# Transposes of x1 placed between the offset matmuls of another group, with a padded stationary operand

**Profile.** One profiled execution on the slowest core, in us unless ns is written; L12 is line 12 of the kernel. 1 busy time (PEld: TensorE's weight loads), 2 busy tenths in 40 slices (PEclk: granted clock), 3 DMA queues, 4 the chain that ended last, 5 costly groups with the idle time before them and its releaser, 6 DMA issues.

```text
span 679.5 us, 13868 instructions; the slowest of 8 cores (674.2 to 679.5 us)
## 1 busy us (share of the span) xinstructions
PE 620.4 (91%) x4848; PEld 593.2 (87%) x4848; DVE 458.8 (68%) x1008; ACT 450.3 (66%) x977; POOL 408.7 (60%) x469
## 2 busy tenths in 40 slices
PE   2719898999889999999899999999889999999898
PEld 1219898999889999899889999899889999899887
DVE  7831466678765577678775577678765577688775
ACT  8406776578766766588766676688766666388453
POOL 1220599656366599556375599466375699466354
PEclk9958999999999999999999999999999999999999
DMA  8928700100087600100087600100087300000023
GB/s 227 239 61 142 164 1 1 49 26 2 1 233 219 183 29 1 50 26 1 4 257 209 195 2 1 50 25 2 25 242 214 98 1 1 1 1 2 1 109 137
DMA packets 40252, 54.93 MB, mean 81 GB/s; under 512 B 17766, under 2 KB 29760, under 8 KB 39728
## 3 DMA queue, kind: packets, MB, share of 16 engines
q1 hardware_dynamic: 40064, 51.16, 26.8%
q10 hardware_dynamic: 120, 2.89, 1.8%
HBM read 37.11 MB, written 16.93 MB: 80 GB/s over the span
## 4 chain that ended last, share of the span: by engine, by line
PE 73%; DVE 8%; POOL 7%; DMA 6%; issue 3%; ACT 3%; SPq 0%; DVEq 0%; POOLq 0%; ACTq 0%
PE ps L944 11%; PE ps L787 8%; PE ps L868 6%; PE ps L869 5%; PE ps L870 5%; PE ps L829 5%; PE ps L834 4%; POOL x L515 4%; PE ps L830 4%; PE ps L831 4%; PE ps L853 4%; PE ps L919 3%; DMA kdram<-z 3%; PE ps L815 3%; PE ps L806 3%
## 5 line engine op out<-in xcount | busy, mean ns | idle before, releaser
L515 POOL TENSOR_TENSOR x<-x,turn 100x322 f32<-100x322 f32 x128 | 159.2, 1266 | 19.3 <-DVE turn L1242 18.7
L494 POOL TENSOR_TENSOR gates<-G,gates 64x256 fp32r<-64x256 f32 x168 | 119.6, 712 | 82.9 <-ACT gates L607 75.9
L541 POOL TENSOR_TENSOR parts<-turn,parts 128x400 fp32r<-128x400 f32 (+1 forms) x84 | 85.5, 1019 | 66.2 <-ACT parts L696 65.0
L1242 DVE TENSOR_TENSOR turn<-ps,turn 100x322 f32<-100x322 f32 x128 | 63.1, 494 | 62.1 <-ACT turn L616 61.8
L616 ACT ACTIVATE turn<-ps 100x322 f32<-100x322 f32 x128 | 56.3, 441 | 66.9 <-PE ps L834 66.3
L868 PE MATMUL ps<-gates,parts 128*100 128x256 f32 x324 | 95.3, 294 | 1.6 <-DVE x L1300 1.0
L869 PE MATMUL ps<-gates,parts 128*100 128x256 f32 x324 | 90.9, 280 | 0.0
L870 PE MATMUL ps<-gates,parts 128*100 128x256 f32 x324 | 90.5, 279 | 0.0
L787 PE MATMUL ps<-toep,xring 128*100 128x128 f32 x542 | 70.6, 283 | 20.6 <-DMA toep<-kdram 17.2
L829 PE MATMUL ps<-Wh,parts 128*100 128x322 f32 x256 | 83.7, 327 | 1.3 <-DVE turn L1242 0.8
L787 PEld LDWEIGHTS ps<-toep,xring 128*100 128x100 f32 x542 | 64.7, 175 | 22.1 <-issue 19.6
(11 more groups left out here) (154 smaller groups left out, 1568.4 us busy)
## 6 DMA issues: line engine op xcount, KB each, us to landing
out_dram<-turn SPq DMA_DIRECT2D x80, 200.0 KB, 2.7
xring<-in_xc_dram SPq DMA_DIRECT2D x30, 400.0 KB, 5.2
x<-in_xt_dram SPq DMA_DIRECT2D x60, 192.0 KB
x<-in_xt_dram ACTq DMA_DIRECT2D x1, 2712.0 KB
toep<-kdram SPq DMA_DIRECT2D x8, 224.0 KB, 6.8
xring<-in_xc_dram SPq DMA_DIRECT2D x7, 200.0 KB, 5.7
G<-in_xc_dram SPq DMA_DIRECT2D x1, 1400.0 KB, 30.1
turn<-in_xc_dram SPq DMA_DIRECT2D x1, 1250.0 KB, 32.5
```

Of the source, the lines that this page charges most:

```text
L494: pool.tensor_tensor(gates[r, GL + at:GL + at + n, r], G[r, GP * g:GP * g + n, :], gates[r, GH + at:GH + at + n, r].bitcast(F32), ALU.subt ...
L515: pool.tensor_tensor(dst, dst, glu[s % 2][0:TK].rearrange("p c f -> p f c"), ALU.add).then_inc(residual_added, 1)
L541: pool.tensor_tensor(vl[:, g % VSLOTS, 0:n, :], vw[:, g % 2, 0:n, :], vh[:, g % VSLOTS, 0:n, :].bitcast(F32), ALU.subtract).then_inc(v_low ...
```

**Timings so far.**

- measured time, median of 2 runs: 680.93 us
- profiled execution: its time, its span: 681.33 us, 679.5 us
- TensorE busy (matmuls): 620.4 us, 91% of the span
- VectorE busy: 458.8 us, 68%
- ScalarE busy: 450.3 us, 66%
- GpSimd busy: 408.7 us, 60%
- share of TensorE in the chain that ended last: 73%
- mean granted TensorE clock of the cores: 0.98 to 0.99

**Reference program.**

```python
y = _s4d(u, ...)                                  # a convolution along frequencies, GELU, a mixing matmul, GLU
x = y.reshape(b, t, c, f).transpose(0, 2, 3, 1) + x             # this sum is x1 below
g = jax.nn.sigmoid(_conv2d(_layernorm(x, w0, b0), Wg, bg, 0))   # 1x1 convolution over channels
x = _conv2d(x, Wi, bi, 0)                                       # 1x1 convolution over channels
y = _conv2d(_layernorm(x * g, w1, b1), Wc, bc, 1)               # 3x1 convolution
```

**Patch.** In the steady loop the four transposes of group k + 1 stood ahead of the products of group k. Now the transposes of group k + 2 stand among the offset matmuls of group k, one ahead of each. The transposes of group 3 move in the same way among the offsets of group 0. `Lt` gets 128 columns in place of 100, of which the last 28 hold zeros, and the offset matmuls write 128 PSUM partitions in place of 100.

```diff
-        Lt = sb("Lt", [P, 4, TK], BF16)
+        Lt = sb("Lt", [P, 4, P], BF16)
...
+                def x1_pair(g, i):
+                    f = 2 * (GP * g + i)
+                    ins = pe.transpose(ps[:, g % 2, TK * i:TK * i + TK], xf[0:TK, C * f:C * f + P], ident[0:TK, 0:TK])
+                    if i == pairs_of(g) - 1:
+                        ins.then_inc(x1_transposed, 1)
+
                 def x1_channels(g):
                     if g >= 2:
                         pe.wait_ge(x1_low_ready, NG * j + g - 1)
                     for i in range(pairs_of(g)):
-                        f = 2 * (GP * g + i)
-                        ins = pe.transpose(ps[:, g % 2, TK * i:TK * i + TK], xf[0:TK, C * f:C * f + P], ident[0:TK, 0:TK])
-                    ins.then_inc(x1_transposed, 1)
+                        x1_pair(g, i)
...
-                def rank_one(k):
+                def offsets_and_channels(k, g):
+
+                    if g < NG:
+                        pe.wait_ge(x1_low_ready, NG * j + g - 1)
+                    step = 0
                     for i in range(0, pairs_of(k), 2):
                         n = min(2, pairs_of(k) - i)
-                        o = ps[0:TK, 4 + 2 * (k % 2) + i // 2, :].rearrange("p (i m c) -> p i m c", i=2, m=2)
+                        o = ps[:, 4 + 2 * (k % 2) + i // 2, :].rearrange("p (i m c) -> p i m c", i=2, m=2)
                         at = GP * P * (k // 4) + P * i
+                        if g < NG and step < pairs_of(g):
+                            x1_pair(g, step)
                         pe.matmul(o[:, 0:n, 0, :], Lt[:, k % 4, :], Rg[:, at:at + P * n],
                                   start=False, stop=False, skip_group_check=True)
+                        if g < NG and step + 1 < pairs_of(g):
+                            x1_pair(g, step + 1)
                         ins = pe.matmul(o[:, 0:n, 1, :], Lt[:, 0, :], Rw[:, 0:P * n],
                                         start=False, stop=True, skip_group_check=True)
+                        step += 2
                     ins.then_inc(gate_offsets_added, 1)
...
-                rank_one(0)
-                rank_one(1)
+                offsets_and_channels(0, 3)
+                offsets_and_channels(1, NG)
                 early_units(LN1_UNITS[1], LN1_UNITS[2])
                 for k in range(2, NG):
-                    if k + 1 < NG:
-                        x1_channels(k + 1)
                     gate_products(k)
-                    rank_one(k)
+                    offsets_and_channels(k, k + 2)
...
+            dve.memset(Lt[:, :, TK:], 0.0).then_inc(vector_setup_done, 1)
+            dve.memset(ps[96:P, 4:8, :], 0.0).then_inc(vector_setup_done, 1)
...
-                dve.tensor_copy(Lt[:, :, :].rearrange("p q t -> p (q t)"), ps[:, 1, 0:2 * TK].bitcast(BF16))\
+                dve.tensor_copy(Lt[:, :, 0:TK], ps[:, 1, 0:2 * TK].bitcast(BF16).rearrange("p (q t) -> p q t", q=4))\
                    .then_inc(factors_ready, 1)
```

More of the change, by code:

```diff
@@ L996, in _ @@
             dve.memset(zero[:, :], 0.0).then_inc(zero_set, 1)
+            dve.memset(Lt[:, :, TK:], 0.0).then_inc(vector_setup_done, 1)
+            dve.memset(ps[96:P, 4:8, :], 0.0).then_inc(vector_setup_done, 1)
+            done[0] += 2
             dve.memset(ms[:, :], 0.0).then_inc(out_evacuated, PRESET)
```

**Effect.** The kernel needs nearly the same time, 0.36% less.

The changed kernel takes 678.97 us against 681.05 us for the kernel before, measured together; the ratio is 0.9964, with a 95% interval of 0.9954 to 0.9974. That is about 2.45 us less (0.0036 x 681).

A forecast was written before the change was run, and what follows sets the result against it. The prediction took TensorE, busy for 91% of the span, to bound the gating stage's steady loop. Its only gain was a shorter wait, 76 x 0.07 or 5 us: 680.9 - 5 = 676 us, range 668 to 683 us.

The forecast's parts named there:

- No weight load to hide: Gating steady loop: an fp32 transpose holds the array about 0.085 us whatever follows, so interleaving and padding gain nothing.
- The wait: Gating steady loop: products wait less for VectorE's multiply, which comes up to 0.2 us earlier; 76 x 0.07 is 5 us.
- The start of the stage: Gating stage ahead of the steady loop over groups 2 to 20: the prediction gave no term for it.
- A cost for each switch between fp32 transpose and bf16 matmul: Interleaved pairs in gating: 0.03 us for each of 304 pairs, 9 us, time 690 us; no chance of its own.
- A gain of 0.04 us a pair from transposes whose loads hide behind an offset: Interleaved pairs in gating: 12 us gained, with the wait 664 us; chance 0.09 for faster by over 2%.

**Why the prediction was wrong: right in its mechanism, twice too large in its size.**

**The main cause.** The change gains 2.45 us because TensorE's products wait less for VectorE's gating multiply, which frees the PSUM banks that they write. Before, the weight load of a group's first product followed that multiply's end by 0.12 us (0.11 to 0.13) in each of the groups 3 to 19 of chunk 0, and over groups 4 to 18 it came 0.08 us on the mean after the last transpose had started. In the changed kernel it comes 0.035 us on the mean after the start of the last offset, so part of the wait is left. With TensorE's order left as it was, and ScalarE taking the sigmoid and VectorE the multiply ahead of the x1 copies, the kernel took 675.83 us against 682.16 us, 0.9907 of the kernel before: the wait alone, wholly removed, is worth some 6.3 us. The prediction called TensorE the bound, busy for 91% of the span; but a steady group took 2.27 us, and 2.20 us with TensorE's order the same and the wait removed, so the loop through ScalarE and VectorE set the pace.

**No weight load to hide: right.** The prediction held that an fp32 transpose keeps the array for about 0.085 us whatever follows, so that putting it beside an offset hides nothing. In the changed kernel a transpose and an offset take 0.20 us together, where they took 0.087 + 0.11 apart. With the padding alone undone the bf16 weight load grew from 98-99 to 125-127 ns, the offset still started 0.09 us after the transpose, and the ratio to the kernel before was 0.9969 against 0.9964. What inside a transpose takes the 0.085 us is not shown. The Trainium skill, "TensorE: Matmul & The Clock Gate", in "Weight-path perf modes — Fast Weight Load (FWL) and DoubleRow", says that the fast load is on for 128 weight columns in a type other than fp32, and that it wins where the free dimension is small. The trace agrees with the shorter load; here, where each offset streams 256 columns, it won no time: chunk 0 took 40.13 us from the first product of group 2 to the first offset of group 20 with the padding and 40.11 us without.

**The wait: right in kind, the failed step in size.** The prediction said that the copy, the sigmoid and the multiply would come "up to 0.2 us earlier", and took 0.07 us for each of 76 groups, 5 us, as if nearly the whole wait of 0.08 us went. This term is the step that failed: it measured 3.0 us, and 2.5 us with the loss at the start of the stage below. The copy and what follows it came 0.09 us earlier: from the start of the last product to ScalarE's copy 1.01 us in place of 1.10. The last of the four interleaved transposes has three offsets ahead of it, where all four offsets stood ahead of the block, so it starts almost as late as the last one of the block did, 0.73 us after the last product in place of 0.81. And the products of group k wait for the multiply of group k - 2, so the 0.09 us are shared by two groups, 0.045 us each, as the mean wait fell from 0.08 to 0.035 us. Measured over the 18 groups from the first product of group 2 to the first offset of group 20, chunk 0 fell from 40.87 to 40.13 us, 0.041 us a group. The right sum is 18 x 0.041 x 4, or 3.0 us.

**The start of the stage: put at nothing.** Group 3's transposes now stand among the offsets of group 0, so the sigmoid of group 0 waits for them as well: in the last chunk it starts 7.83 us after the first x1 transpose, in place of 7.43. In the last chunk, where no other matmuls cover this, the products of group 2 start later by 0.4 us: from the first x1 transpose to the first product of group 2 it was 8.99 us, and is 9.39 us. In the other chunks the same stretch is nearly unchanged (9.71 to 9.73 us). 3.0 - 0.4 - 3 x 0.02 = 2.5 us, as measured.

**The rivals.** The prediction named two, and counted 304 pairs a run for them; as the last group of a chunk holds one pair, there are 292. A cost for each switch between fp32 transpose and bf16 matmul of 0.03 us did not show: a transpose and an offset cost 0.20 us side by side, against 0.197 in separate blocks. A gain of 0.04 us a pair from transposes whose loads hide behind an offset did not show either.

**What to carry to other kernels.**

When an engine looks saturated, check whether its first instruction after a block always starts a fixed moment after another engine's end; here that moment was 0.12 us in both kernels, and it gave the limit away behind a busy share of 91%. To shorten such a loop, move the work that another engine waits for as a whole: the four transposes in one block ahead of the offsets gave 0.9912 of the time of the kernel before, the same four spread between the offsets 0.9964. The reader waits for the last of them, which started 0.38 us after the last product in the block and 0.73 us when spread; the loss at the start of the last chunk, 0.4 us, is part of the difference too. And the cheapest place to shorten it may be another engine's order: the sigmoid and the multiply put first gave 0.9907 with TensorE untouched.

**What the runs showed of the hardware.**

A bf16 weight load of 128 columns takes 98-99 ns in the records, one of 100 columns 125-127 ns; behind an fp32 transpose, neither delayed the next matmul, which started 0.09 us after the transpose with either. An fp32 transpose of 100 moving columns takes 0.087 us in a row of its own, a bf16 one 0.044 us. And placing the transposes between the offsets left TensorE's own work the same within 0.01 us: with the four transposes in one block ahead of the offsets, where nothing waits, a group takes 2.20 us (from one group's first weight load at 147.62 to the next one's at 149.83 it was 2.21), and with the transposes between the offsets 2.225 us, with 0.035 us of wait in it.
